# A recommendation model's forward pass in float32 on TensorE: the bottom layers' weights in buffers of their own, and the first four streamed weight blocks split earlier in the head

## The chip, the cores and the metric

The kernel runs on one core of one Trainium2 chip. The metric is the device time of one execution in microseconds. The engines are named as the profile names them: PE is TensorE's matmul and PEld its weight load, DVE is VectorE, ACT is ScalarE, POOL is GpSimd, SP is SyncE, which issues the plain DMAs; GpSimd issues the gathers.

## The reference

A batch of 2048 samples goes through a bottom network, an interaction of embeddings and a top network, all in float32:

```python
x = numerical_input                                   # (2048, 13)
for w, b in bot_params:                               # 512, 256, 128
    x = jax.nn.relu(x @ w.T + b)
bottom = x
emb = jax.vmap(lambda tbl, idx: tbl[idx])(emb_tables, categorical_inputs.T)   # 26 tables of 12500 x 128
concat = jnp.concatenate([bottom[:, None, :], jnp.transpose(emb, (1, 0, 2))], axis=1)
inter = jnp.einsum('bnd,bmd->bnm', concat, concat)
ti, tj = jnp.tril_indices(NUM_TABLES + 1, -1)
inter_flat = inter[:, ti, tj]
y = jnp.concatenate([bottom, inter_flat, pad], axis=1)   # 128 + 351 + 1
for w, b in top_params[:-1]:                          # 1024, 1024, 512, 256
    y = jax.nn.relu(y @ w.T + b)
w, b = top_params[-1]                                 # 1
return y @ w.T + b
```

## The kernel before

**Precision.** Every float32 operand of a matmul is cut into two parts, hi (the value rounded to the matmul's input format, written by ScalarE or by a cast on VectorE) and lo (the rest, a subtraction on VectorE). A product is three matmuls: hi by hi, hi by lo, lo by hi (lines 674 to 676). A weight is cut the same way: ScalarE copies `raw` to hi, VectorE subtracts.

**Tiling.** The batch is 16 units of 128 samples, and 8 segments of two units (256 samples) each. The bottom network runs once, in the head, in tiles of 512 samples: blocks ("bottom", t, b) with t from 0 to 3 and b from 0 to 6, 28 in all, of which b = 6 writes the network's result. For each unit, GpSimd gathers 128 rows from each of 26 tables with one indirect DMA per table (line 396), in 7 chunks of four tables (the last has two). A step ("chunk", U, k) waits for the chunk's gathers, transposes them on PE (line 764), and has ScalarE and VectorE write hi and lo (lines 525, 560). Of a step ("gram", U, h), 8 a unit, PE makes the products of all pairs, and ScalarE and VectorE add them up in `X` (lines 780, 531, 612). Steps "fwd" and "back" bring the pairs of a segment into the form that the top network reads (lines 789, 539, 620 and 800, 544). The top network is blocks ("block", seg, b), 24 in number or 23, with b below 8 for the first layer (from `W0`), 8 to 19 for the two streamed layers, then the last two.

**Weights.** All raw weights come through the two halves of `raw`. The weights of the bottom layers and of the first top layer are "raw" steps 0 to 9 (`w_lo` counts the subtractions), the 12 blocks of the two streamed layers are "split" steps: ScalarE waits until the raw block has landed, writes hi to one of four ring slots, VectorE writes lo. Two slots are `Wring`, two lie in the upper half of `A`. SyncE then loads the raw block two further on, and saves the cut block to `w_split` in DRAM; from segment 1 on the cut blocks are loaded from there. In the head, `Wring` also holds the bottom layers' weights (hi and lo of raw 2 and 3, and raw 0 as `BW0`), and the upper half of `A` holds outputs of the bottom blocks of odd t.

**Order.** There is no scheduler: `SCHEDULE` is one list of steps, written out by `head_schedule` and `segment_schedule`, and PE, ScalarE and VectorE each walk through it in order, doing their part of each step. So a step moved in the list moves on all three. What each waits for is counted by semaphores. SyncE and GpSimd have lists of their own: SyncE the loads, the splits' loads and saves (lines 350 to 361) and the segments' loads; GpSimd the 416 gathers in order, each chunk's waiting only until PE has transposed the same chunk of the unit before. PE's `products` waits before its bank is written until ScalarE has emptied the block two before (line 475).

In the head the list is: the 28 bottom blocks, with the raw steps at the blocks of `HEAD_RAW` and the first 19 steps of units 0 and 1 at those of `HEAD_FRONT` (unit 0 whole, chunks 0 to 3 of unit 1), then chunks 4 to 6 and the 8 grams of unit 1, fwd, back, chunk 0 of unit 2, the last back, and at the end splits 0 to 3. Then segment 0 begins with block 0; the chunks and grams of units 2 and 3 are woven between its blocks, and splits 4 to 11 stand one block behind the block whose slot they take. Each split waits for `slot_used`, which for the first four is the end of all bottom blocks (`NB`).

Of the kernel before, what the change touches and what calls it, by code (L numbers as in the profile page):

```python
# [33 lines left out]
F32R = mybir.dt.float32r  # L34
I32 = mybir.dt.int32

P = 128
BATCH = 2048
TILE = 512
TILES = BATCH // TILE  # L40
# [27 lines left out]
FWDS = -(-ITEMS // CHUNK)  # L68
# [6 lines left out]
NB = TILES * BOT_BLOCKS  # L75
BOT_SPLIT = 6
# [3 lines left out]
SLOTS = 4  # L80
RAW_HEAD = 10
RAWC = 1024
# [27 lines left out]
def front_steps(seg):  # L110

    steps = []
    for U in range(FIRST_UNIT[seg], FIRST_UNIT[seg] + SEG_UNITS[seg]):
        steps += [("chunk", U, k) for k in range(CHUNKS)] + [PAUSE] + gram_steps(U)
    return steps[AHEAD if seg > 0 else 0:]


def ahead_steps(seg):

    return [("chunk", FIRST_UNIT[seg], k) for k in range(AHEAD)] if seg < SEGS else []  # L120


def gram_steps(U):
    return [("gram", U, h) for h in range(GRAMS)]


def fwd_steps(seg, a, b):
    return [("fwd", seg, f) for f in range(a, b)]


def back_steps(seg, a, b):
    return [("back", seg, k) for k in range(a, b)]
# [19 lines left out]
def head_schedule():  # L152

    bottoms = [("bottom", 0, b) for b in range(4)]
    for t in range(TILES + 1):
        for b in ((t + 1, 0), (t + 1, 1), (t, 4), (t + 1, 2), (t + 1, 3), (t, 5), (t - 1, 6)):
            if 0 <= b[0] < TILES:
                bottoms.append(("bottom", *b))  # L160
    at = {("bottom", 0, 3): [("raw", 3), ("pads",)], ("bottom", 0, 4): [("raw", 4)]}
    rest = [("raw", r) for r in range(5, RAW_HEAD)]
    for r, i in zip(rest, HEAD_RAW):
        at.setdefault(bottoms[i], []).append(r)
    front = [st for st in front_steps(0) if st != PAUSE]
    steps = [("raw", r) for r in range(3)]
    for i, b in enumerate(bottoms):
        steps.append(b)
        steps += at.get(b, [])
        for _ in range(HEAD_FRONT.count(i)):  # L170
            steps.append(front.pop(0))
    steps += front + fwd_steps(0, 0, FWDS) + [("x0", 0)] + back_steps(0, 0, 2) + ahead_steps(1) + back_steps(0, 2, 3)
    return steps + [("split", 0, k) for k in range(SLOTS)]

HEAD_FRONT = [3, 5, 8, 11, 14, 16, 18, 20, 21, 22, 23, 23, 24, 24, 25, 25, 26, 26, 27]
HEAD_RAW = [8, 10, 13, 16, 24]


def segment_schedule(seg):
# [62 lines left out]
TP_AT, TP_A, TP_D, BLK_AT, SPLIT_AT = number_steps()  # L244
# [6 lines left out]
def slot_used(seg, k):  # L251

    if seg == 0 and k < SLOTS:
        return NB
    return BLK_AT["block", seg, L1 + k - SLOTS] if k >= SLOTS else BLK_AT["block", seg - 1, L3 + k - SLOTS]


def dlrm(nc, idx, xt, bw0, bw1, bw2, bias, w4, b4, wt0, wt3, wstream, tables, w_split, y):
    with ExitStack() as ctx:
        def sb(name, shape, dt):  # L260
            return ctx.enter_context(nc.sbuf_tensor(name, shape, dt))

        def sem(name):
            return ctx.enter_context(nc.semaphore(name))
# [3 lines left out]
        W3 = sb("W3", [P, 2, RAWC], F32R)  # L268
        W4 = sb("W4", [P, 2, 2], F32R)
        Wring = sb("Wring", [P, 2, 2, RAWC], F32R)  # L270
        raw = sb("raw", [P, 2, RAWC], F32)
        w4raw = sb("w4raw", [P, 2], F32)

# [22 lines left out]
        ring = [Wring[:, 0], Wring[:, 1], rest[:, 0:2], rest[:, 2:4]]  # L296
        Bwide = B[:].rearrange("p (a c) n -> p a (c n)", c=2)
        XS = W3[:].rearrange("p a b -> p (a b)")
        BW0 = Wring[:, 1, 0, TILE:2 * TILE]

        idx_landed = sem("idx_landed")
        small_landed = sem("small_landed")
# [16 lines left out]
        block_done = sem("block_done")  # L319
# [131 lines left out]
        def raw_parts(r):  # L451

            if r == 0:
                return raw[0:96, 0, 0:512], BW0[0:96], BW0, (32, 64)
            if r in (1, 4):
                half = XS[:, RAWC * (r // 4):RAWC * (r // 4 + 1)]
                return raw[0:96, r % 2, :], half[0:96], half, (64, 96)
            if r == 2:
                return raw[:, 0, :], Wring[:, 0, 0, :], Wring[:, 0, 1, :], (0, P)
            if r == 3:  # L460
                return raw[:, 1, 0:256], Wring[:, 1, 0, 0:256], Wring[:, 1, 1, 0:256], (0, P)
            if r < 9:
                return raw[:, r % 2, :], W0[:, 0, r - 5], W0[:, 1, r - 5], (0, P)
            return raw[:, 1, :], W3[:, 0], W3[:, 1], (0, P)
# [3 lines left out]
        def _(act):  # L468
# [9 lines left out]
            def step(kind, *a):  # L478
                st = (kind, *a)
# [9 lines left out]
                elif kind == "split":  # L489
                    _, k = a  # L490
                    act.wait_ge(raw_landed[k % 2], 16 * ((raw_number(k) - 1) // 2 + 1))
                    act.wait_ge(block_done, slot_used(0, k))
                    if k >= SLOTS:
                        act.wait_ge(w_saved[k % SLOTS], 16 * (k // SLOTS))
                    act.activation(ring[k % SLOTS][:, 0], raw[:, k % 2], ACT.Copy).then_inc(w_hi, 1)
# [17 lines left out]
                elif kind == "chunk":  # L513
                    U, k = a
# [26 lines left out]
                elif kind == "back":  # L541
                    seg, k = a
# [118 lines left out]
        def _(pe):  # L661
            def products(st, k_tiles, width=TILE, half=None):

                out = mp[:, mp_bank(st), 0:width]
                last_k = len(k_tiles) - 1
                for k, (whi, wlo, xhi, xlo, wait) in enumerate(k_tiles):
                    if half is not None and k * 2 // len(k_tiles) != half:
                        continue  # L670
                    if wait:
                        pe.wait_ge(*wait)
                    o = out[0:whi.shape[1]]
                    pe.matmul(o, whi, xhi, start=(k == 0), stop=False)  # L674
                    pe.matmul(o, whi, xlo, start=False, stop=False)  # L675
                    last = pe.matmul(o, wlo, xhi, start=False, stop=(k == last_k))  # L676
                if half != 0:
                    last.then_inc(block_done, 1)
# [11 lines left out]
            def step(kind, *a):  # L690
                st = (kind, *a)
# [5 lines left out]
                if kind == "bottom":  # L697
                    t, b = a
                    if b < 4:

                        pe.wait_ge(w_lo, 2 if t < 2 else 5)
                        pe.matmul(mp[:, mp_bank(st), :], BW0[0:96, b * P:(b + 1) * P],
                                  XS[0:96, t * TILE:(t + 1) * TILE], start=True, stop=True).then_inc(block_done, 1)
                    elif b < 6:
                        m = b - 4
                        pe.wait_ge(w_lo, 3)
                        products(st, [(Wring[:, 0, 0, k * 256 + m * P:k * 256 + (m + 1) * P],
                                       Wring[:, 0, 1, k * 256 + m * P:k * 256 + (m + 1) * P],
                                       *bottom_tiles(t, k)[:2], (h_lo, SPLIT_AT["bottom", t, k])) for k in range(4)])
                    else:  # L710
                        pe.wait_ge(w_lo, 4)
                        products(st, [(Wring[:, 1, 0, k * P:(k + 1) * P], Wring[:, 1, 1, k * P:(k + 1) * P],
                                       *bottom_tiles(t, 4 + k)[:2], (h_lo, SPLIT_AT["bottom", t, 4 + k]))
                                      for k in range(2)])
                elif kind in ("part", "block"):
# [30 lines left out]
                    elif b < L4:  # L746
                        m = b - L3
# [4 lines left out]
                    else:  # L752
                        if seg == 0:
                            pe.wait_ge(w4_ready, 1)
                        c = slice((b - L4) * 256, (b - L4 + 1) * 256)
                        products(st, [(W4[:, 0, k:k + 1], W4[:, 1, k:k + 1], B[:, 8 + k, c], B[:, 10 + k, c],
                                       ready(L3, k) if b == L4 else None) for k in range(2)], 256)
                elif kind == "chunk":
                    U, k = a
# [32 lines left out]
                elif kind == "back":  # L792
                    seg, k = a
# [78 lines left out]
```

## Time and profile before

| | |
|---|---|
| median of 3 runs | 653.92 us (653.03 to 966.42) |
| the profiled execution | 649.92 us |
| its span | 647.8 us |
| mean granted TensorE clock in it | 0.971 of full speed |

The span is the time from the first to the last instruction that the profile shows; 2.1 us lie around it. All times of the trace count from the span's start. A row of a timeline is: start, duration, engine, line and operation, tiles and shapes, how many instructions it merges, and in brackets how long the engine was idle before it and what ended that. A row of waits is: who waited for whom, the total in us, how many times, the longest.

### The profile page before, as it was taken

Reading aid. Unit: us, or ns where it says so; the run is one execution under the profiler, and the core shown is the slowest. Engines: PE = TensorE matmul, PEld = TensorE weight load, DVE = VectorE, ACT = ScalarE, POOL = GpSimd, SP = SyncE. Lnnn points to the kernel's source line nnn. Section 1 sums busy time; section 2 is a strip of 40 time slices with the busy share of each in tenths; the row PEclk is TensorE's granted clock in tenths of the full one; section 3 lists DMA queues with packets and bytes.
Section 4 is the critical chain, followed back from the end, with each engine's and each line's share of the span. In section 5 each row is a group of like instructions: output and inputs, shape, how many; then the busy total and the mean of one; then the engine's idle time right before and its main releaser. Section 6 shows DMA issues by size and latency. Waiting matters only on the chain.

```text
span 647.8 us, 12770 instructions
## 1 busy us (share of the span) xinstructions
PE 595.7 (92%) x4688; PEld 564.8 (87%) x4688; DVE 442.4 (68%) x1312; ACT 348.0 (54%) x964; POOL 420.0 (65%) x425
## 2 busy tenths in 40 slices
PE   2788585898999999999999999999999999999997
PEld 1567364898999998999899999999999999998997
DVE  5888565796877676767777677766776777666322
ACT  3566463575656455555555555655564656464212
POOL 6777777777767777777777777777777777300000
PEclk9989957898999999999999999999999999999999
DMA  4452315769864996299718992698359944973390
GB/s 133 120 152 77 82 52 184 296 208 390 314 250 125 308 326 227 63 323 338 260 50 293 332 303 59 237 332 304 110 184 332 320 147 129 314 284 138 122 364 35
DMA packets 30704, 139.54 MB, mean 215 GB/s; under 512 B 8851, under 2 KB 9107, under 8 KB 18355
## 3 DMA queue, kind: packets, MB, share of 16 engines
q1 hardware_dynamic: 17332, 111.46, 47.5%
q0 software_dynamic: 13312, 27.29, 15.0%
q8 instruction: 37, 0.61, 0.4%
q14 instruction: 23, 0.19, 0.1%
HBM read 126.12 MB, written 12.59 MB: 214 GB/s over the span
## 4 chain that ended last, share of the span: by engine, by line
PE 76%; POOL 9%; DVE 5%; issue 4%; ACT 3%; DMA 3%; SPq 0%; ACTq 0%; POOLq 0%
PE mp L674 19%; PE mp L676 19%; PE mp L675 19%; POOL G L396 8%; PE gp L780 8%; PE tp L764 6%; PE tp L789 3%; DVE X L612 2%; DMA G<-tables,idx_all 2%; PE tp L800 1%; DMA raw<-wstream 1%; ACT staged L475 1%; DVE B L557 1%; ACT X L531 1%; ACT R L539 1%
## 5 line engine op out<-in xcount | busy, mean ns | idle before, releaser
L396 POOL DMA_INDIRECT G<-tables,idx_all x416 | 417.4, 1003 | 137.6 <-issue 121.0
L475 ACT ACTIVATE staged<-mp,biases 128x256 f32<-128x256 f32 (+1 forms) x200 | 99.4, 500 | 180.8 <-PE mp L676 176.3
L531 ACT ACTIVATE X<-gp 32x108 f32<-32x108 f32 (+1 forms) x512 | 128.7, 251 | 45.2 <-PE gp L780 35.5
L612 DVE TENSOR_TENSOR X<-gp,X 32x108 f32<-32x108 f32 (+1 forms) x512 | 136.2, 266 | 16.0 <-ACT X L531 7.9
L780 PE MATMUL gp<-E 128*123 128x256 f32 x512 | 85.5, 294 | 7.2 <-DVE X L612 5.3
L674 PE MATMUL mp<-B,W 128*128 128x256 f32 (+2 forms) x272 | 82.2, 302 | 9.2 <-ACT staged L475 8.7
L674 PE MATMUL mp<-A,Wring 128*128 128x256 f32 (+1 forms) x288 | 88.6, 308 | 1.9 <-ACT staged L475 1.9
L560 DVE SCALAR_TENSOR_TENSOR E<-E,tp 128x512 fp32r<-128x512 f32 (+1 forms) x112 | 72.0, 644 | 20.8 <-ACT E L525 19.6
L676 PE MATMUL mp<-A,Wring 128*128 128x256 f32 (+1 forms) x288 | 85.7, 297 | 0.0
L675 PE MATMUL mp<-A,Wring 128*128 128x256 f32 (+1 forms) x288 | 85.6, 297 | 0.0
L780 PEld LDWEIGHTS gp<-E 128*123 128x123 f32 x512 | 71.5, 192 | 12.1 <-DVE X L612 9.0
L525 ACT ACTIVATE E<-tp 128x512 fp32r<-128x512 f32 (+1 forms) x112 | 63.4, 568 | 31.8 <-PE tp L764 31.5
L566 DVE CAST A<-staged 128x256 fp32r<-128x256 f32 (+1 forms) x112 | 38.1, 340 | 61.0 <-ACT staged L475 59.8
L675 PE MATMUL mp<-B,W 128*128 128x256 f32 (+2 forms) x272 | 77.4, 284 | 0.0
L676 PE MATMUL mp<-B,W 128*128 128x256 f32 (+2 forms) x272 | 77.3, 284 | 0.0
L764 PE MATMUL tp<-ident,G 128*128 128x128 f32 x416 | 65.4, 281 | 12.7 <-DMA G<-tables,idx_all 9.5
L674 PE MATMUL mp<-A 128*128 128x256 f32 x256 | 74.7, 292 | 0.0
L566 DVE CAST B<-staged 128x256 fp32r<-128x256 f32 (+1 forms) x88 | 30.7, 349 | 63.8 <-ACT staged L475 63.6
L676 PE MATMUL mp<-A 128*128 128x256 f32 x256 | 72.9, 285 | 0.0
L675 PE MATMUL mp<-A 128*128 128x256 f32 x256 | 72.8, 284 | 0.0
L764 PEld LDWEIGHTS tp<-ident,G 128*128 128x128 f32 x416 | 49.1, 143 | 16.4 <-DMA G<-tables,idx_all 11.2
L674 PEld LDWEIGHTS mp<-B,W 128*128 128x128 f32 (+2 forms) x272 | 50.7, 187 | 12.8 <-ACT staged L475 9.2
(72 smaller groups left out, 1224.8 us busy)
## 6 DMA issues: line engine op xcount, KB each, us to landing
Wring<-w_split SPq DMA_DIRECT2D x42, 1024.0 KB, 5.8
A<-w_split SPq DMA_DIRECT2D x42, 1024.0 KB
G<-tables,idx_all POOLq DMA_INDIRECT x416
raw<-wstream SPq DMA_DIRECT2D x12, 512.0 KB, 6.0
w_split<-Wring SPq DMA_DIRECT2D x6, 1024.0 KB, 8.6
w_split<-A SPq DMA_DIRECT2D x6, 1024.0 KB, 8.8
raw<-wt SPq DMA_DIRECT2D x5, 512.0 KB, 3.7
raw<-xt SPq DMA_DIRECT2D x2, 384.0 KB, 3.9
```

Of the source, the lines that this page charges most:

```text
L396: pool.indirect_dma_start(G[:, t * D:(t + 1) * D], None, tables, bass.IndirectOffsetOnAxis(idx_all[:, U * TABLES + t:U * TABLES + t + 1], ...
L475: act.activation(staged[:, (ns - 1) % 2, 0:w], mp[:, mp_bank(st), 0:w], ACT.Relu, bias=biases[:, col:col + 1]).then_inc(block_emptied, 1)
L525: act.activation(hi, src, ACT.Copy, scale=0.5).then_inc(tp_act, 1)
L531: act.activation(dst, src[:, :, 0], ACT.Copy).then_inc(gp_act, 1)
L560: return dve.scalar_tensor_tensor(dst, half.bitcast(F32), -2.0, full, ALU.mult, ALU.add)
L566: dve.tensor_copy(hi[:, 0:w], whole).then_inc(h_hi, 1)
L612: last = dve.tensor_tensor(dst, src[:, :, 1], dst, ALU.add)
L674: pe.matmul(o, whi, xhi, start=(k == 0), stop=False)
L675: pe.matmul(o, whi, xlo, start=False, stop=False)
L676: last = pe.matmul(o, wlo, xhi, start=False, stop=(k == last_k))
L764: last = pe.transpose(tp[:, tp_bank(st), i * P:(i + 1) * P], G[:, t * D:(t + 1) * D], ident[:])
L780: last = pe.matmul(gp[0:GRAM_M, h % 2, i], half, both, start=True, stop=True)
```

## The change

Three tensors `BW1`, `BW2` and `BW0` are added, and the bottom layers' weights stand in them and no longer in `Wring`. `slot_used` says that splits 0 and 1 wait for no block, and splits 2 and 3 for block ("bottom", 3, 5), the last that reads the upper half of `A`. Splits 0 and 1 are placed behind the bottom blocks with numbers 24 and 26 in the list (counted from 0; they are ("bottom", 3, 4) and ("bottom", 2, 6)), and splits 2 and 3 between chunks 5 and 6 of unit 1. Raw 9, the last of the raw steps, moves from behind block 24 to behind block 22. The end of the head has no splits any more.

```diff
@@ head_schedule
+    for c, i in enumerate(HEAD_SPLIT):
+        at.setdefault(bottoms[i], []).append(("split", 0, c))
...
-    steps += front + fwd_steps(0, 0, FWDS) + [("x0", 0)] + back_steps(0, 0, 2) + ahead_steps(1) + back_steps(0, 2, 3)
-    return steps + [("split", 0, k) for k in range(SLOTS)]
+    steps += front[:2] + [("split", 0, c) for c in range(len(HEAD_SPLIT), SLOTS)] + front[2:]
+    steps += fwd_steps(0, 0, FWDS) + [("x0", 0)] + back_steps(0, 0, 2) + ahead_steps(1) + back_steps(0, 2, 3)
+    return steps
...
-HEAD_RAW = [8, 10, 13, 16, 24]
+HEAD_RAW = [8, 10, 13, 16, 22]
+HEAD_SPLIT = [24, 26]
@@ slot_used
     if seg == 0 and k < SLOTS:
-        return NB
+        return BLK_AT["bottom", TILES - 1, BOT_SPLIT - 1] if k >= 2 else 0
@@ dlrm
+        BW1 = sb("BW1", [P, 2, RAWC], F32R)
+        BW2 = sb("BW2", [P, 2, TILE // 2], F32R)
+        BW0 = sb("BW0", [P, TILE], F32R)
...
-        BW0 = Wring[:, 1, 0, TILE:2 * TILE]
@@ raw_parts
             if r == 2:
-                return raw[:, 0, :], Wring[:, 0, 0, :], Wring[:, 0, 1, :], (0, P)
+                return raw[:, 0, :], BW1[:, 0], BW1[:, 1], (0, P)
             if r == 3:
-                return raw[:, 1, 0:256], Wring[:, 1, 0, 0:256], Wring[:, 1, 1, 0:256], (0, P)
+                return raw[:, 1, 0:256], BW2[:, 0], BW2[:, 1], (0, P)
@@ ScalarE, split
-                    act.wait_ge(block_done, slot_used(0, k))
+                    if k >= 2:
+                        act.wait_ge(block_done, slot_used(0, k))
```

PE's bottom blocks read `BW1` and `BW2` in the same way. The lines of the changed kernel stand 6 or 7 further down than before: 475 is 481, 495 is 502, 525 is 532.

ScalarE, end of the head and start of segment 0, before. The rows are the last back steps, the four splits (`Wring` and `A` from `raw`), and the emptying of block 0 (`staged`):

```order
L544 ACTIVATE B<-tp 128x256 x2
L525 ACTIVATE E<-tp 128x128x4
L544 ACTIVATE B<-tp 96x256
L495 ACTIVATE Wring<-raw 128x1024 x2
L495 ACTIVATE A<-raw 128x1024 x2
L475 ACTIVATE staged<-mp,biases 128x256
```

The same place in the changed kernel:

```order
L551 ACTIVATE B<-tp 128x256 x2
L532 ACTIVATE E<-tp 128x128x4
L551 ACTIVATE B<-tp 96x256
L481 ACTIVATE staged<-mp,biases 128x256
L532 ACTIVATE E<-tp 128x128x4
```

The four splits are gone from between the last back step and the emptying of block 0.

ScalarE, end of the bottom blocks and chunks of unit 1, before (`bottom_out` is the last bottom layer, `E<-tp` the chunks, `E<-bottom_out` the item of the bottom network, which goes with chunk 6):

```order
L525 ACTIVATE E<-tp 128x128x4
L502 ACTIVATE bottom_out<-mp,biases 128x512
L525 ACTIVATE E<-tp 128x128x4 x2
L502 ACTIVATE bottom_out<-mp,biases 128x512
L525 ACTIVATE E<-tp 128x128x4 x3
L522 ACTIVATE E<-bottom_out 128x128
L525 ACTIVATE E<-tp 128x128x2
```

The same place in the changed kernel:

```order
L532 ACTIVATE E<-tp 128x128x4
L509 ACTIVATE bottom_out<-mp,biases 128x512
L502 ACTIVATE Wring<-raw 128x1024
L532 ACTIVATE E<-tp 128x128x4 x2
L509 ACTIVATE bottom_out<-mp,biases 128x512
L532 ACTIVATE E<-tp 128x128x4 x3
L502 ACTIVATE A<-raw 128x1024 x2
L529 ACTIVATE E<-bottom_out 128x128
L532 ACTIVATE E<-tp 128x128x2
```

Split 1 stands behind the third bottom tile's result, and splits 2 and 3 between chunk 5 and chunk 6 of unit 1. VectorE's list has its subtractions at the same places. Split 0 stands further up, where raw 9 stood, and raw 9 two blocks before it.

## Rows read from the trace of the kernel before

**Rows 1.** The page's first table: busy time, share, instructions.
```profile
PE 595.7 (92%) x4688; PEld 564.8 (87%) x4688; DVE 442.4 (68%) x1312; ACT 348.0 (54%) x964; POOL 420.0 (65%) x425
```

**Rows 2.** Waits from 100 to 190 us: PE's longest.
```profile
PE mp L674 <- ACT staged L475: 7.8, 1, 7.8
```

**Rows 3.** Timeline of PE from block 2 of segment 0 on.
```profile
115.39 0.58 PE L674 MATMUL mp<-B,W 128*128 128x256 f32 x1 [7.82 <-ACT staged L475]
115.77 0.42 PE L675 MATMUL mp<-B,W 128*128 128x256 f32 x1
...
117.90 0.41 PE L676 MATMUL mp<-B,W 96*128 96x256 f32 x1
...
119.61 0.35 PE L674 MATMUL mp<-B,W 128*128 128x256 f32 x1
...
121.30 0.28 PE L675 MATMUL mp<-B,W 128*128 128x256 f32 x1
...
122.49 0.28 PE L676 MATMUL mp<-B,W 96*128 96x256 f32 x1
```

**Rows 4.** Timelines of ACT and DVE, the four splits ahead of block 0's emptying.
```profile
102.49 2.00 ACT L495 ACTIVATE Wring<-raw 128x1024 fp32r<-128x1024 f32 x2
109.72 1.06 ACT L495 ACTIVATE A<-raw 128x1024 fp32r<-128x1024 f32 x1 [5.23 <-DMA raw<-wstream]
113.91 1.06 ACT L495 ACTIVATE A<-raw 128x1024 fp32r<-128x1024 f32 x1 [3.14 <-DMA raw<-wstream]
114.88 0.46 ACT L475 ACTIVATE staged<-mp,biases 128x256 f32<-128x256 f32 x1
...
103.57 2.36 DVE L557 TENSOR_TENSOR Wring<-raw,Wring 128x1024 fp32r<-128x1024 f32 x2 [0.19 <-ACT Wring L495]
```

**Rows 5.** Timelines of PE, ACT and DVE: chunks 5 and 6 of unit 1.
```profile
78.32 0.72 PE L764 MATMUL tp<-ident,G 128*128 128x128 f32 x4 [4.84 <-DMA G<-tables,idx_all]
79.37 0.69 PE L764 MATMUL tp<-ident,G 128*128 128x128 f32 x2 [0.32 <-DMA G<-tables,idx_all]
79.58 0.42 ACT L522 ACTIVATE E<-bottom_out 128x128 fp32r<-128x128 f32 x1
80.64 0.40 DVE L560 SCALAR_TENSOR_TENSOR E<-E,tp 128x256 fp32r<-128x256 f32 x1
```

**Rows 6.** POOL's gathers from 6 to 146.5 us as a group, and single ones.
```profile
L396 POOL DMA_INDIRECT G<-tables,idx_all x104: 940/944/2257, 6.1 to 146.3; - x104
  issue: 30.5, 100
...
45.24 1.23 DVE L557 TENSOR_TENSOR W<-raw,W 128x1024 fp32r<-128x1024 f32 x1 [1.07 <-ACT W L486]
45.48 1.80 POOL L396 DMA_INDIRECT G<-tables,idx_all  x1 [0.30 <-issue]
...
76.46 0.94 POOL L396 DMA_INDIRECT G<-tables,idx_all  x1 [0.30 <-issue]
...
147.13 1.23 DVE L557 TENSOR_TENSOR A<-raw,A 128x1024 fp32r<-128x1024 f32 x1
```

**Rows 7.** The chain that ended last, and PE's timeline, at chunk 6 of unit 3.
```profile
146.27 7.72 DMA G<-tables,idx_all
...
154.04 0.69 PE L764 MATMUL tp<-ident,G 128*128 128x128 f32 x2 [2.38 <-DMA G<-tables,idx_all]
...
157.08 0.38 PE L674 MATMUL mp<-A 128*128 128x256 f32 x1
```

**Rows 8.** Busy us of engines by stretch, then clock, DMA share, GB/s.
```profile
72.00:80.00 8.00, 2.83 (x17) 1.81 (x15) 2.13 (x4) 2.57 (x5) 6.07 (x7) 0.92 0.25 59
107.50:115.40 7.90, 0.09 (x2) 0.01 (x1) 1.62 (x2) 2.54 (x4) 6.32 (x6) 0.63 1.01 383
139.00:147.00 8.00, 7.60 (x66) 7.43 (x66) 7.73 (x17) 5.91 (x14) 6.17 (x7) 1.00 1.00 377
```

**Rows 9.** Waits from 160 us to the end: PE's longest.
```profile
PE gp L780 <- DVE X L612: 2.0, 7, 0.9
```

More of the change, by code:

```diff
@@ L706, in step @@
                         pe.wait_ge(w_lo, 3)
-                        products(st, [(Wring[:, 0, 0, k * 256 + m * P:k * 256 + (m + 1) * P],
-                                       Wring[:, 0, 1, k * 256 + m * P:k * 256 + (m + 1) * P],
+                        products(st, [(BW1[:, 0, k * 256 + m * P:k * 256 + (m + 1) * P],
+                                       BW1[:, 1, k * 256 + m * P:k * 256 + (m + 1) * P],
                                        *bottom_tiles(t, k)[:2], (h_lo, SPLIT_AT["bottom", t, k])) for k in range(4)])
@@ L711, in step @@
                         pe.wait_ge(w_lo, 4)
-                        products(st, [(Wring[:, 1, 0, k * P:(k + 1) * P], Wring[:, 1, 1, k * P:(k + 1) * P],
+                        products(st, [(BW2[:, 0, k * P:(k + 1) * P], BW2[:, 1, k * P:(k + 1) * P],
                                        *bottom_tiles(t, 4 + k)[:2], (h_lo, SPLIT_AT["bottom", t, 4 + k]))
```

## The prediction

> **What bounds the kernel now.** I read the page's first table, then the waits of the stretch behind the head, then the timelines of TensorE, ScalarE, VectorE and GpSimd there, and last the chain that ended last. The first table says that PE is busy 595.7 of 647.8 us [rows 1]. So outside a few holes the kernel runs at TensorE's pace, and only a hole can give time back. The waits from 100 to 190 us are led, on PE, by 7.8 us in one piece in which the top layers' matmul waits for ScalarE [rows 2]; one more of over 2 us stands there, a transpose that waits 2.38 us for gathered table rows [rows 7]. From 160 us to the end no wait of PE is over 0.9 us [rows 9]. The change aims at the first. The timelines say what it is. PE is through block 1 of segment 0 and one more chunk of transposes at 115.39 - 7.82 = 107.57, and starts block 2 at 115.39 [rows 3]. ScalarE, meanwhile, stands in its four splits: two at 102.49, then one at 109.72 after waiting 5.23 us for its weights, then one at 113.91 after 3.14 us more, and only then, at 114.88, does it empty block 0's bank [rows 4]. The splits' raw weights arrive late because each is requested when the split two before it is done, and the queues are full there: DMA share 1.01 from 107.5 to 115.4 [rows 8].
>
> The second hole decides what that is worth. The transposes of chunk 6 of unit 3 (two tables, the last of that unit) start at 154.04 after 2.38 us of idle, and the chain says why: the gather issued at 146.27 took 7.72 us to come [rows 7]. That gather is number 104, the last of 4 units of 26. The 104 gathers run from 6.1 to 146.3 with nothing between them but their own issue gaps, 100 of them 30.5 us together [rows 6]; the three that are left are no longer. In these 140 us GpSimd never loses time to TensorE. **So the time at which PE can do chunk 6 of unit 3 is set by GpSimd's chain of gathers and not by PE**, and PE would have been there at 154.04 - 2.38 = 151.66.
>
> **The change part by part.**
> Splits 2 and 3 leave the place ahead of block 0's emptying; 0 and 1 had left it too. In the new order ScalarE goes from the last back step straight to emptying block 0. The hole of 7.82 us goes. With it goes its echo: after the hole PE steps 0.213 us from matmul to matmul (115.77 to 117.90 in ten steps), and later 0.119 (121.30 to 122.49 in ten) [rows 3], which are the levels of 1.2 and 2.4 GHz. The low step lasts to the row at 119.61, for some 16 matmuls at 0.094 us more each and four transposes, 1.9 us in all.
>
> Split 0 takes raw 9's place behind the fourth-last bottom block, raw 9 moves up two blocks, and split 1 stands behind the next-to-last. Between 55 and 75 us VectorE and ScalarE thus get two more weight operations of 1.2 and 1.1 us (the one at 45.24 is such a one [rows 6]). They are hidden: PE waits there 4.84 us for unit 1's gathers, until 78.32 [rows 5]. Without that cover they would cost 2.4.
>
> Splits 2 and 3 stand between chunks 5 and 6 of unit 1, where nothing hides them. Before, VectorE goes from chunk 5 to chunk 6 at once and ends it at 81.04 [rows 5]. Now it waits 1.08 us for ScalarE's first split (102.49 to 103.57) and subtracts for 2.36 us [rows 4]; from 79.58, where ScalarE goes on to chunk 6 [rows 5], that ends at 83.02, and with 0.7 for the rest of chunk 6 at 83.7. That is 2.7 us later, and the grams, the pair transposes and block 0 follow in a chain. To that comes what the two earlier subtractions do to unit 1's gathers: the gather at 45.48, beside the subtraction at 45.24, took 1.80 instead of 0.94 us [rows 6], so 0.5 to 0.9 each, 1.2 in all. The chain to block 2 is then 3.9 us late: PE starts it at 107.57 + 3.9 = 111.5 instead of 115.39.
>
> On SyncE's queue nothing changes its order, but the first four saves and the loads of blocks 2 to 5 come right behind the splits, at about 66 to 84 us instead of behind 104. There is room: from 72 to 80 us the DMA share is 0.25 at 59 GB/s, from 107.5 to 115.4 it is 1.01 at 383 [rows 8]. Split 3's weights, asked for at about 73 after split 1, need some 5 us and are there before 80. The later splits 4 to 11 keep their places and come earlier with PE.
>
> Moving the bottom weights to buffers of their own and dropping the wait of splits 0 and 1 costs no instruction; it lets the two splits be early, and that is all.
>
> Up to block 2 the gain is 115.39 - 111.5 = 3.9, and 1.9 of clock: PE would be at chunk 6 of unit 3 at 151.66 - 5.8 = 145.9. But its last gather is not even issued before 146.27. **PE then waits some 6 us instead of 2.38, spread over that unit's last three chunks, and the 5.8 us are gone.** What is left is how much earlier or later gather 104 lands. That has two terms.
> - Issue. The same subtractions stand beside the same chain of gathers, only earlier; but split 7's, at 147.13 and so behind the issue of gather 104 [rows 6], now comes ahead of it. One more at 0.5 to 0.9, at most two: I take +0.5, bounds 0 and 1.9.
> - Landing. Gather 52, issued at 76.46, was there for PE by 79.37, in 2.9 us, at a DMA share of 0.25; gather 104 took 7.72 at a share of 1.00 [rows 5, 7, 8]. Each split sends 1.5 MB behind it (a load of 128 x 1024 floats and a save of twice that). The burst behind split 7 now follows 147.13 and would come some 5 us earlier, and that of split 8 would come in near 147, so gather 104 falls between two bursts more than into one. I take the middle, 5.3, and both ends as bounds.
> Landing at 146.27 + 0.5 + 5.3 = 152.1, against 154.0: 1.9 us gained. Back goes some clock: behind the wait of 2.38 the low step lasted 12 to 13 matmuls, 154.38 to 157.08 [rows 7], worth 1.1 us; behind the 7.82 it cost 1.9 [rows 3]. I charge half the difference, 0.4. Sum -1.5 us. Behind it PE has no wait of over 0.9 us to the end [rows 9], so this passes through. Against the profiled execution's own 649.92 us (span 647.8 and 2.1 around it) that is 648.4; the median of the runs is 4.0 above that execution, so the forecast on its scale is 653.92 - 1.5 = 652.4.
>
> The Trainium skill speaks against the issue term. Its page "SBUF — State Buffer", section "Who interferes with whom", says that a tensor_tensor with both inputs in SBUF takes only the read side of the port pair shared with GpSimd, and infers that descriptor generation needs the write side, so such a subtraction would leave a gather alone. By that rule the term is 0 and the sum -2.0. The trace shows gathers drawn out beside these very subtractions (1.80 beside the one at 45.24), so I stay with the row.
>
> **The rivals.**
> A. *Gather 104 lands as in an idle queue* (faster, by more). Landing 146.27 + 2.9 = 149.2, gain 4.9, and clock 0 to 0.4: 648.8 us. For it: the bursts move away by 5 us. Against: the share was 1.00 from 139 to 147, and splits 4 to 8 still run there.
> B. *Gather 104 lands later than now* (slower). Its place is chunk 6 of unit 3, its price the gathers' drawing out plus a landing that stays at 7.72 however the burst lies, plus the longer low clock. 146.77 + 7.72 = 154.5, +0.5, and the full 0.8 of clock: +1.3, 655.2 us. With the upper bound of the issue term, 1.9 for 0.5, it is +2.7, 656.6 us. It decides once issue and flight together end behind 154.0. For it: PE waiting earlier at chunks 4 and 5 holds split 8 and its burst to about 147. The Trainium skill has the rule beside it: "DMA: Bandwidth & Descriptors", section "Queues, rings and completion order", says that each DMA engine takes turns between its queues packet by packet. By that rule a gather is slowed whenever any weight traffic is there, not by how much is queued. The trace has only the two ends, 2.9 and 7.72, and can't tell them apart.
> C. *The gathers don't hold PE* (the change gives what the hole promises). Then -5.8 and the old 2.38 with its 1.1 of clock too, -9.3: 644.6 us. For it only that the hole is on the chain that ended last; against it the issue time of gather 104, which PE can't move since GpSimd never waits for it.
> D. *The change doesn't take the hole away*: split 3's weights come late, or the head loses more than 3.9 us. Up to a further loss of 8.1 us (154.04 - 145.9) the wait at 154 absorbs it, so it gives about the forecast; beyond, say by 3 us, 656.9 us.
>
> **How the numbers follow.** Forecast 0.52, B 0.28, A 0.14, C 0.03, D beyond the cover 0.03. The range reaches from A to the far end of B: 648.8 to 656.6; C and most of D lie outside. A measurement of this kernel can tell about 2% (13 us) from no change. Faster by more would need 640.8, which even C does not reach; slower by more, 667, is beyond B and D. I leave 0.01 and 0.02 for what I have not seen: 0.97 within.
>
> **What would show it.** Right, step by step: in the waits of the changed kernel the 7.8 us of PE on ScalarE's emptying are gone; block 2 starts at about 111; ScalarE has splits 2 and 3 at about 81; gather 104 is still issued at 146 to 148; PE waits for gathers 4 to 9 us between 140 and 155, and passes chunk 6 of unit 3 at 150 to 155. The prediction is wrong if gather 104 is issued clearly before 146 or PE passes chunk 6 before 149 (then C), if block 2 starts after 115 (then D), or if holes that were not there turn up behind 160 us.

## The result and the profile after

| | before | changed |
|---|---|---|
| median, first timing | 653.04 us (20 executions) | 648.15 us (20) |
| second timing (after_5) | 652.98 us (18) | 648.32 us (12) |
| ratio, 95% interval | | 0.9933 [0.9917, 0.9949]; 0.9936 [0.9912, 0.9961] |
| the first profiled execution | 649.92 us, span 647.8 | 648.41 us, span 646.6 |

The change gains 0.65%, some 4.3 us by the ratios, 4.9 and 4.7 by the medians. The forecast was 652.4 us with a range from 648.8 to 656.6; the median lies below it. The first profiled pair, though, differs by 1.5 us, just what the forecast's sum says. How both can be is what the runs had to find out.

The changed kernel's waits from 100 to 190 us (who waited for whom, total us, times, longest):

```profile
PEld tp L771 <- DMA G<-tables,idx_all: 4.1, 2, 3.0
...
PE tp L771 <- DMA G<-tables,idx_all: 3.6, 2, 2.8
```

The row of [rows 2], 7.8 us of PE on ScalarE, has no successor: PE's longest kind of wait there is now for gathers. The head pays for it. Timelines of ACT, DVE and PE, where the splits stand now (`Wring<-raw` and `A<-raw` are splits 0 to 3, `gp<-E` is a gram, `mp<-B,W` a block of the top network):

```profile
67.97 1.05 ACT L502 ACTIVATE Wring<-raw 128x1024 fp32r<-128x1024 f32 x1
74.77 1.05 ACT L502 ACTIVATE Wring<-raw 128x1024 fp32r<-128x1024 f32 x1
81.12 1.99 ACT L502 ACTIVATE A<-raw 128x1024 fp32r<-128x1024 f32 x2
...
82.20 2.36 DVE L564 TENSOR_TENSOR A<-raw,A 128x1024 fp32r<-128x1024 f32 x2 [0.26 <-ACT A L502]
84.48 0.41 DVE L567 SCALAR_TENSOR_TENSOR E<-E,bottom_out 128x128 fp32r<-128x128 f32 x1
...
85.26 2.07 PE L787 MATMUL gp<-E 128*123 128x256 f32 x8 [2.68 <-DVE E L567]
...
107.03 0.58 PE L681 MATMUL mp<-B,W 128*128 128x256 f32 x1
...
112.55 0.36 PE L681 MATMUL mp<-B,W 128*128 128x256 f32 x1
```

Splits 2 and 3 sit between chunks 5 and 6 of unit 1; PE's first gram waits for them. Block 0 starts at 107.03, block 2 at 112.55 instead of 115.39 [rows 3]. Then the gathers. PE's timeline at unit 3's chunks 4 to 6, and POOL's issue of gather 104:

```profile
145.96 1.11 PE L771 MATMUL tp<-ident,G 128*128 128x128 f32 x4 [2.82 <-DMA G<-tables,idx_all]
150.38 1.12 PE L771 MATMUL tp<-ident,G 128*128 128x128 f32 x4 [0.74 <-DMA G<-tables,idx_all]
153.85 0.63 PE L771 MATMUL tp<-ident,G 128*128 128x128 f32 x2
...
146.90 0.95 POOL L402 DMA_INDIRECT G<-tables,idx_all  x1 [0.30 <-issue]
```

PE comes to unit 3 some 4.8 us earlier (chunk 2 starts at 139.27 us, before at 144.09) and gives them back at chunks 4 and 5. Chunk 6 is passed at 153.85, against 154.04 in [rows 7]: the cap the forecast named is there, though no longer as a wait at chunk 6 itself. The same stretches as [rows 8] (busy us of PE, PEld, DVE, ACT, POOL; granted clock, DMA share, GB/s):

```profile
72.00:80.00 8.00, 5.82 (x36) 4.38 (x35) 6.80 (x15) 6.08 (x12) 6.17 (x7) 1.00 0.83 260
107.50:115.40 7.90, 7.90 (x56) 7.90 (x56) 4.26 (x10) 3.04 (x7) 6.07 (x7) 0.78 0.23 52
139.00:147.00 8.00, 4.91 (x37) 4.75 (x38) 5.89 (x10) 2.94 (x5) 6.17 (x7) 0.88 0.98 377
```

Traffic has moved from behind the head (share 1.01, now 0.23) into it (0.25, now 0.83); at unit 3 it is 0.98 still. Of the clock: after the gather wait of 2.82 us, PE has the lower level (1.2 GHz) all through 147 to 154 in this execution, granted clock 0.50, where it was 0.99 before. So most of the 4.8 us is not lost as waiting: the waits for unit 3's gathers are only 1.2 us longer than before (3.6 against 2.4), and the slower matmuls between them take the rest.

### The profile page after: what moved, and what is told of

The parts are those of the page before. It is cut to its first block, busy times and chain, and to the rows that moved or that the text cites. A ratio compares the mean times of both kernels' runs of the same rounds, so it can differ in the third digit from the quotient of the medians.

```text
span 646.6 us, 12768 instructions
## 1 busy us (share of the span) xinstructions
PE 598.6 (93%) x4688; PEld 566.7 (88%) x4688; DVE 443.6 (69%) x1312; ACT 348.8 (54%) x964; POOL 419.1 (65%) x425
## 4 chain that ended last, share of the span: by engine, by line
PE 77%; POOL 8%; DVE 7%; issue 3%; ACT 3%; DMA 1%; ACTq 0%; POOLq 0%
PE mp L681 20%; PE mp L682 19%; PE mp L683 19%; PE gp L787 8%; POOL G L402 7%; PE tp L771 7%; PE tp L796 3%; DVE X L619 3%; DMA G<-tables,idx_all 1%; PE tp L807 1%; ACT staged L481 1%; DVE B L564 1%; DVE A L564 1%; ACT R L546 1%; DVE B L573 1%
## 5 line engine op out<-in xcount | busy, mean ns | idle before, releaser
L681 PE MATMUL mp<-A,Wring 128*128 128x256 f32 x256 | 75.1, 294 | 0.0
L683 PE MATMUL mp<-A,Wring 128*128 128x256 f32 x256 | 72.7, 284 | 0.0
L682 PE MATMUL mp<-A,Wring 128*128 128x256 f32 x256 | 72.6, 284 | 0.0
L771 PEld LDWEIGHTS tp<-ident,G 128*128 128x128 f32 x416 | 49.4, 144 | 19.4 <-DMA G<-tables,idx_all 12.9
L564 DVE TENSOR_TENSOR A<-staged,A 128x256 fp32r<-128x256 f32 (+1 forms) x112 | 52.2, 466 | 3.8
```

Of the source, the lines that this page charges most:

```text
L564: return dve.tensor_tensor(dst, full, hi.bitcast(F32), ALU.subtract)
L771: last = pe.transpose(tp[:, tp_bank(st), i * P:(i + 1) * P], G[:, t * D:(t + 1) * D], ident[:])
```

## The experiments

**Two theories.** G, the forecast's: unit 3's gathers alone cap PE, and behind them it is free. W: beside them, at nearly the same height, stands the weight stream. Raw loads are asked for only two splits ahead, ScalarE stands in a split until the load has landed, and emptyings and gram halves of VectorE queue behind it.

**More profiled executions** (before_2, before_3, before_4 and after_2, after_3, after_4 are the two kernels again, unedited; after_5 the changed one with a timing as well).

> The kernel before, once more. The median of its runs lies 3.4 us above the execution that was profiled (653.04 against 649.65 to 649.92). Theory 1 (unit 3's gathers set when PE passes chunk 6 of unit 3, and how long the last gather flies differs from execution to execution): in this execution the PE wait at chunk 6 of unit 3 differs from 2.38 us by what the span differs from 647.8, within 1 us. Theory 2 (the spread lies in the granted clock elsewhere): that wait stays near 2.4 us and the span differs by low-clock stretches at other places.

> The changed kernel, once more. Theory 1: PE passes chunk 6 of unit 3 at 149 to 154 us after two or three waits for gathers, and from there to the end it takes 492 to 494 us as in the kernel before. Theory 2: chunk 6 is passed at 153 to 155 as in the first profile, and the time from there to the end differs.

> The kernel before once more with a profile. If the forecast's choice of scale was wrong (the first profiled execution, 649.9 us, stood at the fast end of this kernel's executions, not a constant 4 us below the others), this one is nearer to the median, 651 to 654, and what it has more than the first stands in segment 0 between 139 and 177 us (the second segment's forward pass begins at 176 to 178 instead of 175.0) or in further waits for gathers in later segments. If a profiled execution is simply some 4 us faster than an unprofiled one, it is 649 to 650.5 again.

> As before_3, a further profiled execution of the kernel before: same numbers expected.

> The changed kernel once more with a profile: 647 to 649 us and the second segment's forward pass at 173 to 174.5, if the profiled executions are like the others; 644 to 645 if profiled ones are 4 us faster than the rest.

> As after_3, a further profiled execution of the changed kernel: same numbers expected.

> The changed kernel timed once more, beside after_raw4 on the same chip. The profiled executions of the two kernels, four of each, differ by 3.0 us in the mean (652.1 and 649.1), the medians of the first timing by 4.9. If both are samples of one spread the ratio comes out between 0.992 and 0.996.

Measured, read from PE's timelines (us). "Lost in later segments" is what the segments behind that point take beyond 67.9 us each:

| execution | time | block 2 starts | chunk 6 of unit 3 | from it to segment 1's forward pass | lost in later segments |
|---|---|---|---|---|---|
| before | 649.92 | 115.39 | 154.04 | 20.95 | 0 |
| before_2 | 651.83 | 114.50 | 153.04 | 22.10 | 1.9 |
| before_3 | 652.05 | 115.60 | 153.20 | 23.39 | 0.8 |
| before_4 | 654.51 | 117.22 | 153.54 | 24.12 | 1.4 |
| mean | 652.1 | 115.7 | 153.5 | 22.6 | 1.0 |
| after | 648.41 | 112.55 | 153.85 | 20.07 | 0 |
| after_2 | 648.65 | 114.74 | 154.69 | 19.44 | 0 |
| after_3 | 649.71 | 114.04 | 154.91 | 20.25 | 0 |
| after_4 | 649.57 | 115.95 | 153.71 | 20.20 | 1.1 |
| after_5 | 646.42 | 113.82 | 151.31 | 20.39 | 0 |
| mean | 648.6 | 114.2 | 153.7 | 20.1 | 0.2 |

This table settles most of the case. At chunk 6 of unit 3 the two kernels are level (153.5 and 153.7). The gain comes **behind** it: 2.6 us up to segment 1 and 0.8 in later segments. Less the 0.2 us by which chunk 6 is later, that makes 3.2, the difference of the mean spans; the mean times differ by 3.5. And the first execution of the kernel before, from which everything was argued, was the only one of four in which the 2.6 us hardly showed: it is also the fastest of them, 3.1 us below its kernel's median. The expectation that profiled executions are like the others held; that they run 4 us faster fell. So did the first theory of before_2, that the flight of unit 3's last gather makes the spread: PE's wait for it is 0.9 us shorter there (1.47 for 2.38), and the span is 2.0 us longer.

What the lost time is, before_4 shows. Its ScalarE, splits 7 to 10, and PE and VectorE at the second pair of grams that follow:

```profile
148.60 1.07 ACT L495 ACTIVATE A<-raw 128x1024 fp32r<-128x1024 f32 x1 [1.73 <-DMA raw<-wstream]
153.01 1.06 ACT L495 ACTIVATE Wring<-raw 128x1024 fp32r<-128x1024 f32 x1 [2.01 <-DMA raw<-wstream]
157.42 1.06 ACT L495 ACTIVATE Wring<-raw 128x1024 fp32r<-128x1024 f32 x1 [1.88 <-DMA raw<-wstream]
161.66 1.06 ACT L495 ACTIVATE A<-raw 128x1024 fp32r<-128x1024 f32 x1 [1.85 <-DMA raw<-wstream]
162.75 1.08 ACT L531 ACTIVATE X<-gp 32x108 f32<-32x108 f32 x4
...
162.75 1.22 DVE L557 TENSOR_TENSOR A<-raw,A 128x1024 fp32r<-128x1024 f32 x1 [1.34 <-ACT A L495]
164.01 1.10 DVE L612 TENSOR_TENSOR X<-gp,X 32x108 f32<-32x108 f32 x4
...
165.17 1.16 PE L780 MATMUL gp<-E 128*123 128x256 f32 x4 [2.96 <-DVE X L612]
```

Read it upwards: PE's gram at 165.17 waits 2.96 us for VectorE's addition, that one stands behind split 10's subtraction and ScalarE's half, and split 10 waited 1.85 us for its load. Four splits in a row wait, at 4.2 to 4.4 us a split; each sends 1.5 MB, a load and a save. The same splits in the changed kernel (after_4):

```profile
145.33 1.06 ACT L502 ACTIVATE A<-raw 128x1024 fp32r<-128x1024 f32 x1 [1.31 <-DMA raw<-wstream]
149.88 1.06 ACT L502 ACTIVATE Wring<-raw 128x1024 fp32r<-128x1024 f32 x1 [2.16 <-DMA raw<-wstream]
154.97 1.07 ACT L502 ACTIVATE Wring<-raw 128x1024 fp32r<-128x1024 f32 x1
159.41 1.06 ACT L502 ACTIVATE A<-raw 128x1024 fp32r<-128x1024 f32 x1
...
162.92 0.74 PE L787 MATMUL gp<-E 128*123 128x256 f32 x4 [0.85 <-DVE X L619]
```

Split 7 starts 3.3 us earlier (3.2 in the mean of all nine), and while PE is held at its gathers the stream catches up, so that splits 9 and 10 find their weights. PE's wait for VectorE there is 0.85 us in four of the five executions (1.30 in after_5), where it is 0.85, 2.04, 3.21 and 2.96 before. All nine executions follow one pattern: where ScalarE waits 1.2 to 2.1 us for its loads at both of splits 9 and 10 (before_2 to before_4), PE's wait is over 2 us; with 0.16 and 0.47 us (after_5) it is 1.30; where split 10 finds its weights (the other five) it is 0.85.

The wait brings a second price with it. From that gram to segment 1's forward pass PE takes 12.5 us in the three executions with the long wait, 11.1 in the first one, and 11.0 in all five of the changed kernel: the matmuls behind the long wait run at the lower clock for a while (granted clock 0.86 to 0.93 from 165 to 177 us in those three, 1.00 in the other six). In the mean, 1.3 of the 2.6 us are the wait, and 1.1 the slower matmuls behind it.

So the earlier start is eaten at PE's gathers, as forecast, but not by the weight stream, which keeps its lead.

**Parts of the change.** buffers_only: the kernel before with the new tensors and the new `slot_used`, but the old order. splits23_late: the changed kernel with splits 2 and 3 at the head's end. raw9_at_24: the changed kernel with raw 9 in its old place.

```diff
# splits23_late
-    steps += front[:2] + [("split", 0, c) for c in range(len(HEAD_SPLIT), SLOTS)] + front[2:]
+    steps += front
...
+    return steps + [("split", 0, k) for k in range(len(HEAD_SPLIT), SLOTS)]
# raw9_at_24
-HEAD_RAW = [8, 10, 13, 16, 22]
+HEAD_RAW = [8, 10, 13, 16, 24]
```

> The bottom weights in buffers of their own, and the list of steps as before: the four splits at the end of the head. Nothing should move: ratio to the kernel before 0.999 to 1.001, the hole of 7.8 to 9.4 us ahead of block 2 still there. If the buffers were worth something by themselves, it would be under 0.998. Its profile is also one more sample of how the kernel before spends its time behind 170 us.

> The changed kernel with splits 2 and 3 back at the end of the head (0 and 1 stay early). Their weights land long before, so the two splits cost ScalarE 2.0 us there, with nothing to wait for, and unit 1's chunk 6 is not held up. PE's wait ahead of block 2 is 1 to 2 us instead of 7.8, block 2 starts 0.5 to 1.5 us earlier than in the changed kernel. Theory of the cap by gathers: the time is the changed kernel's within 1 us (ratio to before 0.992 to 0.994). Rival (what PE gains at block 2 goes through): ratio 0.990 to 0.992.

> The changed kernel with raw 9 back behind bottom block 24, just ahead of split 0. The hole of 2.6 to 2.9 us that PE has at 60 us in the changed kernel (a gram waits for VectorE's additions behind raw 9) shrinks to the 1.5 of before, but raw 9 and split 0 then stand together further down. I expect PE at chunk 5 of unit 1 no later than in the changed kernel, the same gathers there, and the same time within 0.2%.

Measured: buffers_only 651.94 us, 0.9989 [0.9963, 1.0016], its hole 7.59 us and PE's later wait for VectorE 3.50 us: no effect. splits23_late 647.98 us, 0.9926 [0.9894, 0.9958], the whole gain with only splits 0 and 1 (and raw 9) early, and a wait for VectorE of 0.94 us. raw9_at_24 649.37 us, 0.9942 [0.9920, 0.9965]: its interval overlaps the change's. In time all three came out as expected. What gains is that the first splits, and with them the loads behind them, are asked for earlier; where exactly 2 and 3 stand doesn't matter.

**One cap taken away.** u3_late: the changed kernel with unit 3's chunks and grams up to three half-blocks later in segment 0. before_no_u2 and after_no_u2: the two kernels without unit 2's 26 gathers (that part is left out; its transposes read what lies in `G`), so that unit 3's are issued earlier.

```diff
# u3_late
+LATE = [0] * 13 + [1, 2, 2, 3, 3, 3, 3, 3, 3, 3, 3, 2, 2, 1, 0]
...
+        if late:
+            upto = max(put, upto - LATE[i]) if i < len(slots) - 1 else len(front)
# no_u2
-            for U in range(UNITS):
+            for U in [U for U in range(UNITS) if U != 2]:
...
-                    pe.wait_ge(gathered[k], 16 * WIDTH[k] * (U + 1))
+                    pe.wait_ge(gathered[k], 16 * WIDTH[k] * (U + (U < 2)))
```

> The kernel before without the 26 gathers of unit 2 (its chunks transpose unit 1's rows), so that unit 3's gathers come about 30 us earlier. The gathers as cap: PE's wait of 2.4 us at chunk 6 of unit 3 goes with its low clock (1.1), the hole of 7.8 us ahead of block 2 stays; ratio to before 0.993 to 0.996 (3 to 4.5 us).

> The changed kernel with the same 26 gathers left out. The gathers as cap (my forecast's theory): it gains 4.8 us at chunk 2 of unit 3 (139.27 against 144.09) and keeps them, so 8 to 9 us under before, ratio about 0.987, and 4.5 to 5.5 under the kernel before without those gathers. Rival (the gathers don't hold PE in a typical execution, and the 4.9 us measured are the hole's full worth): leaving them out changes the changed kernel by less than 1 us, ratio 0.992 to 0.994.

> The changed kernel with unit 3's chunks woven in three half blocks later in segment 0 and its grams closer together behind them; the same steps, none left out. Cap by gathers: PE's waits for unit 3's gathers (2.8 and 0.7 us) and the low clock behind them (some 30 matmuls at 0.094 us more) go, and the first fwd step of segment 1 starts 3 to 6 us earlier than at 173.9, ratio to before 0.984 to 0.989. Rival 1 (the gathers cost nothing in a typical execution): ratio as the changed kernel's, 0.993. Rival 2 (the weight stream is the next cap: splits 8 to 11 wait for their raw blocks on a full DMA): the waits move to grams behind split 9 or 10, gain under 1.5 us.

Measured: before_no_u2 651.31 us, 0.9977 [0.9955, 0.9999]; after_no_u2 648.32, 0.9931 [0.9904, 0.9958]; u3_late 649.18, 0.9940 [0.9915, 0.9965]. Against G, taking the gathers' waits away gave the changed kernel nothing in the medians; G's expectations (0.993 to 0.996, about 0.987, and 0.984 to 0.989) all missed. The profile of after_no_u2 shows where it went. PE passes chunk 6 of unit 3 at 147.47 us instead of 153.85, with waits of 0.20 and 0.30 us for gathers, splits 7 to 10 wait 1.59 to 2.05 us each for their loads, and the wait for VectorE is back:

```profile
158.50 1.18 PE L787 MATMUL gp<-E 128*123 128x256 f32 x4 [2.97 <-DVE X L619]
```

Of 6.4 us, 2.9 are left at segment 1's forward pass in this execution, one of the fastest of its six (645.64 us; the median is 648.32). In before_no_u2 the hole is 9.42 us and the wait for VectorE 3.08. u3_late's ScalarE shows the same:

```profile
143.72 1.06 ACT L507 ACTIVATE A<-raw 128x1024 fp32r<-128x1024 f32 x1 [2.76 <-DMA raw<-wstream]
148.18 1.06 ACT L507 ACTIVATE Wring<-raw 128x1024 fp32r<-128x1024 f32 x1 [2.54 <-DMA raw<-wstream]
152.50 1.06 ACT L507 ACTIVATE Wring<-raw 128x1024 fp32r<-128x1024 f32 x1 [1.93 <-DMA raw<-wstream]
156.55 1.06 ACT L507 ACTIVATE A<-raw 128x1024 fp32r<-128x1024 f32 x1 [1.65 <-DMA raw<-wstream]
```

PE no longer waits for unit 3's gathers, runs into the weight stream, and splits 7 to 10 wait as in before_4; PE waits for VectorE instead, 2.16 us at the longest. Two caps of nearly one height: W.

**The other cap.** before_raw4 and after_raw4: two more buffers for raw weights, loads four splits ahead. In after_raw4 they lie where `BW1` was, loaded once block ("bottom", 3, 5) is done. The two with _u3late have the edit above as well. after_raw4_b times after_raw4 once more, beside after_5.

```diff
# before_raw4
+        raw2 = sb("raw2", [P, 2, RAWC], F32)
...
+            for k in range(2, 4):
+                sp.dma_start(stream_raw(k)[0], wstream[k]).then_inc(stream_raw(k)[1], 16)
...
-                if k + 2 < STREAM:
-                    sp.dma_start(raw[:, k % 2, :], wstream[k + 2]).then_inc(raw_landed[k % 2], 16)
+                if k + 4 < STREAM:
+                    sp.dma_start(stream_raw(k)[0], wstream[k + 4]).then_inc(stream_raw(k)[1], 16)
```

> The kernel before with two more buffers for raw weights, so that each streamed block's load is asked for four splits ahead, not two; order of the steps unchanged. In the kernel before ScalarE waits 5.23 and 3.14 us for the loads of splits 2 and 3. Here these loads are long there, four splits take 4 x 1.06 us from 102.5, and block 0 is emptied at about 107: the hole before block 2 should shrink from 7.8 us to under 1. If the wait of the four splits was for the loads alone, and what stood in the way behind it is what stops the change too, this kernel gets the same gain as the change without moving a split: 648 to 649 us, with its waits at 139 to 165 us. If the weight stream (1.5 MB for each split, some 4.4 us, two loads ahead) is the second cap, the deeper buffers take from that too, and it comes out below the change, 646 to 648. If GpSimd's gathers are the only cap (chunk 6 of unit 3 not before about 152 to 154): no better than 650.

> The changed kernel with raw loads four splits ahead (the two further buffers lie where the bottom layer's second weights were). Two more loads of 0.5 MB move from behind 131 us, where the DMA share is 0.93 to 1.00, to about 100 us, where it is 0.23. If the stream's two-deep loads are what holds ScalarE, and the grams behind it, from 147 to 165 us, the waits behind unit 3's chunks go, 1 to 2 us less than the change: 646.5 to 647.5. If the gathers of unit 3 decide, it is the change's time within 1 us: 647.5 to 649.

> As the last one, and unit 3's chunks three half-blocks later: both things that were found to wait between 139 and 165 us are given room at once. With one of them relieved, the time stayed at the change's (u3_late 649.2, after_no_u2 648.3). Two caps of nearly one height predict that only both together pay: PE's 4 us of waits and 1 to 3 us of low clock from 139 to 165 us go, 643 to 646 us. If the transfers' bandwidth is the cap (share 1.00 from 139 to 165, whatever the order), the waits only move: 647 to 649.5.

> The kernel before (its buffers and its head, four splits behind the head) with loads four ahead and unit 3's chunks three half-blocks later. PE should come out of the head 4 us before the changed kernel (block 2 at 107.5 to 108.5 instead of 112.5). If both caps are relieved, 641 to 645 us, the best of all. If bandwidth is the cap from 139 us on, PE catches up with it sooner and waits longer: 647 to 650.

> after_raw4 timed once more. If loads four splits ahead take anything from the waits for unit 3's gathers and from the stream, it stands 1 to 2 us below after_5 on the same chip; if its first 646.2 was the luck of six executions, the two agree within 0.5 us.

| kernel | median, us | ratio to before, 95% |
|---|---|---|
| before_raw4 | 648.08 | 0.9933 [0.9909, 0.9957] |
| after_raw4 | 646.17 | 0.9901 [0.9872, 0.9930] |
| after_raw4_b | 645.35 | 0.9907 [0.9873, 0.9941] |
| after_raw4_u3late | 646.49 | 0.9903 [0.9873, 0.9934] |
| before_raw4_u3late | 645.84 | 0.9896 [0.9861, 0.9931] |

before_raw4 leaves every split where it was. Its ScalarE, and PE behind it:

```profile
103.27 2.00 ACT L504 ACTIVATE Wring<-raw 128x1024 fp32r<-128x1024 f32 x2
105.16 2.00 ACT L504 ACTIVATE A<-raw 128x1024 fp32r<-128x1024 f32 x2
107.06 0.46 ACT L484 ACTIVATE staged<-mp,biases 128x256 f32<-128x256 f32 x1
...
110.39 0.63 PE L773 MATMUL tp<-ident,G 128*128 128x128 f32 x4 [0.73 <-DVE E L569]
115.82 0.66 PE L773 MATMUL tp<-ident,G 128*128 128x128 f32 x4 [1.52 <-DMA G<-tables,idx_all]
119.29 0.44 PE L773 MATMUL tp<-ident,G 128*128 128x128 f32 x2 [2.82 <-DMA G<-tables,idx_all]
```

The four splits take 3.9 us where they took 12.5 [rows 4], the 7.8 us hole is gone (0.73 us are left), and the kernel has the change's ratio, 0.9933. So the hole was the wait for two loads, not the four splits' work. Behind it ScalarE never waits for a load, PE's wait for VectorE is 0.85 us, and from chunk 6 of unit 3 to segment 1 it takes 19.4 us: the same gain at the same place, with no split moved. Part of it returns at once as waits for unit 2's gathers, which now land through a full queue (DMA share 1.02 from 115.4 to 125).

after_raw4 has no wait for streamed weights on ScalarE at all, keeps waits for unit 3's gathers (1.69 and 1.96 us in after_raw4_b), and stands 2 and 3 us below the change by the medians of two timings, 2 us by the ratios. The two intervals of ratios overlap each time, so this much is likely, not certain. The expectation that both remedies together pay more than one (643 to 646) missed: with u3_late's order on top, 646.5, and PE, now earlier, waits 2.49 us for the same unit's gathers again and 0.85 us at 219.55. All four deep-buffered kernels but before_raw4 stand near 646, and before_raw4_u3late's 645.84 is the best ratio, by less than the intervals can tell; it missed its 641 to 645 too. What caps these kernels, GpSimd's issue or the queues that stay full, was not separated.

## Why the prediction was wrong

Its answer on the profiled pair (-1.5) agrees with the measured one (648.41 - 649.92 = -1.5) by luck. Step by step:

- *"The hole of 7.82 us goes"*, and its echo in the clock, 1.9 us. Right, in all five executions of the changed kernel: a lead of 1.5 us at block 2 is one of 3.5 at unit 3's chunk 2.
- *"The chain to block 2 is then 3.9 us late."* Too little. Block 0 starts at 107.03 to 110.22 where it started at 100.92 to 102.93: 6.6 us later in the mean. Block 2 gains 1.5 us in the mean, not 3.9. In four of the five executions PE waits 6.25 to 7.31 us for chunk 5's gathers of unit 1 and then 4.24 us at the gram behind the splits, 3.2 more than in the first execution before (1.04), where the forecast had 2.7. The forecast called the room in the queues free because the share was 0.25; the moved saves and loads made it 0.83 to 0.95. GpSimd issues gather 50, chunk 5's last, on time (73.97 before, 73.85 to 74.66 in those four), but it comes 6.9 to 7.9 us later, where it came 4.4 us later before, and 2.8 and 2.6 in before_3 and before_4. splits23_late, which has those gathers late too, gains as much, so this mis-sized term cost nothing that shows in the time.
- *"The time at which PE can do chunk 6 of unit 3 is set by GpSimd's chain."* Right in what it says of the time: 153.5 before, 153.7 after in the mean, though PE reaches unit 3's chunk 2 3.5 us earlier; without unit 2's gathers it is 147.47. But *"PE then waits some 6 us"* is too much: it waits 2.1 to 4.8 us there, 3.4 in the mean against 1.4 before. The rest of the lead goes in slower matmuls: the granted clock from 139 to 154 us is 0.70 to 0.94 in the five executions, 1.00 in the four before.
- *Issue +0.5.* Right on average: gather 104 is issued at 145.4 to 146.6 before, at 144.2 to 147.7 after, 0.5 us later in the mean. The spread of 3.5 us within one kernel is as large as anything argued about, so the mean alone proves little. That such a subtraction holds a gather up, though, the nine traces show (last section).
- *"I take the middle, 5.3."* Wrong. Before it flies 7.35 to 7.72 us where PE waits for it; after, 7.00 in after_2, the one execution that shows it, and at most 6.95 in the first. At a share near 1.0 it lands nearly as late as before, and chunk 5, waited for up to 4.07 us, takes its place. The 1.9 us were not there.
- *"Behind it PE has no wait of over 0.9 us to the end, so this passes through."* **The step that failed.** It was true of the one execution on the page. In the other three the wait for VectorE at the grams is 2.04 to 3.21 us, the weight stream's lag, and the change removes it: with the low clock behind it and what else lies up to segment 1, 2.6 us in the mean. The sum has no term for it. Its clock term had the wrong sign as well: +0.4 us were charged behind chunk 6, and the low clock there costs 1.1 less, not more. In the same trace stood the hint: ScalarE already waited 0.68, 1.67 and 0.32 us for raw loads at splits 7, 8 and 9 there, with the DMA share at 1.00: the stream had no slack left.
- *"The median of the runs is 4.0 above that execution, so the forecast on its scale is 652.4."* Wrong as a step: 4.0 was not a constant around every profile but the distance of a lucky execution from its kernel's middle. The changed kernel's five profiled ones stand at 648.6 in the mean, its medians at 648.2 and 648.3.
- The rivals: A's number, 648.8, is near the result, but its mechanism (the gather lands after 2.9 us) isn't what happened. (648.8 also takes 0.2 us of clock as a gain, 653.92 - 4.9 - 0.2, where the sum charges clock.) B and D had their conditions partly met (later issue, later head), at no price. The rule that the forecast set against its issue term, that such a subtraction leaves a gather alone, is contradicted by the traces.

What stays open: the profiled executions of the two kernels, nine in all, differ by 3.5 us in the mean, the medians by 4.7 and 4.9. The rest lies within their spread, but was not traced. Nor was it settled what sets the isolated waits for gathers in later segments (1.0 us per execution before, 0.2 after; u3_late and after_raw4_u3late have one too).

## What to carry over

When a hole goes, look for every resource whose queue is full behind it, and give each its own arrival time. Here two stood so near each other that taking one away alone gave nothing in the median, and only one showed as a wait of the critical engine in the execution on the page; the other showed as small waits of ScalarE. If a split or copy waits for its load, try deeper buffering first: here it gave the same gain as reordering, and probably 2 us more on top of it. And where executions of one kernel spread by some 6 us, one profile is a sample: a forecast of a few us needs two or three, or must carry that spread in its range.

## What was not expected

- Two executions of the kernel before differ by up to 4.6 us in their profiles, of which 3.2 us stand in the 22 us behind chunk 6 of unit 3, where the DMA share is near 1.0. PE's wait at the first hole is 6.67 to 9.86 us in the four, and gather 104's issue varies by 1.2 us (by 3.5 in the changed kernel). Once the stream is over, a segment takes 67.9 us but for a late gather here and there.
- A gather's flight followed the traffic, and was already near its long end with a share of 0.9. Where PE waited for it in the nine executions, it was 2.6 to 4.4 us at a share of about 0.25, 5.4 to 7.9 at 0.83 to 0.95, and 6.1 to 7.8 at 0.91 to 1.00.
- A subtraction of a weight block on VectorE holds a gather up. In the nine executions, 88 gathers between 42 and 243 us start while a single such subtraction (1.2 us) runs and has more than 0.15 us left. Every one ends 0.80 to 0.84 us after the subtraction does, and takes 0.98 to 1.95 us instead of 0.94, as that at 45.48 in [rows 6]. Where the subtraction starts after the gather did, the gather takes 0.94 to 1.13. So what one costs depends on where in it the next gather starts.
